# A two-lane attention and mixture-of-experts kernel: first stack copies on two queues, one mixture tile's sum on GpSimd, identity turns and a projection moved

### What is the reference?

```python
x = x + attn_a(layernorm(x), Wq, Wk, Wv, Wo)      # 16 heads of 64, causal; attn_a itself returns its input + out @ Wo
x = x + ffn(layernorm(x), Wg, bg, We, be)         # 8 experts, top 2
x = x + attn_b(layernorm(x), ...)                 # 16 heads of 8, scores * exp(-alpha * |i - j|), biases bq, bk, bv, bo
x = x + ffn(layernorm(x), Wg, bg, We, be)         # the same weights again

def ffn(x, Wg, bg, We, be):
    gate = softmax(x @ Wg + bg)
    topk_vals, topk_idx = top_k(gate, 2)
    gate_sparse = one_hot_sum(topk_vals, topk_idx)
    gate_sparse = gate_sparse / sum(gate_sparse, axis=-1)
    y = einsum('bsi,eoi->bseo', x, We) + be
    return einsum('bseo,bse->bso', y, gate_sparse)
```

### What was edited?

1. A lane's first quad is issued by two engines: ScalarE issues the last 2 (lane 0) or 4 (lane 1) of its 8 DMAs, SyncE the others. Later quads stay with SyncE.
2. In the last mixture of both lanes GpSimd sums the scaled products of tile 2 by halving and adds the residual; TensorE sums tile 3 alone, and the biases of tile 2 move to the plain bias matmuls. VectorE's last additions become three a lane.
3. In both mixtures ScalarE scales two products before it copies the transposed gates, and the bias matmuls come one slot later.
4. Between lane 0's and lane 1's turned heads TensorE does 16 identity transposes (`HEAD_TURNS`); the 40 of the head of B become 24.
5. Lane 0's projection of attention B comes in slot 4 of its tail, with its turned heads, no longer in slot 6.
6. In the head of B lane 0 normalises in slot 1 (was 3), the first split of queries comes in slot 7 (was 8), the padding of the values on GpSimd goes ahead of the inverse deviation and waits for the end of the lane's mixture, and GpSimd's `second_input` moves from the head to slot 4 of the tail.

```diff
+POOL_TILE = MIX_TILES
+POOL_SUMS = [[False, False], [True, True]]
+POOL_STEPS = 4
+PROJECT_B_AT = [4, 6]
-CLOCK_TURNS = 40
+CLOCK_TURNS = 24
+HEAD_TURNS = 16
+NORMALISE_B_AT = [1, 3]
+STACKS = [(r, pair) for r in range(REPS) for pair in range(2)]
+STACKS_BY_ACT = [2, 4]
+STACK_ACT_AT = [10, 8]

+def summed_products(stage, l):
+    return [n for n in range(MIXED_PRODUCTS, len(PRODUCTS)) if not (POOL_SUMS[stage][l] and PRODUCTS[n][0] == POOL_TILE)]
...
@@ SyncE, stack
-                for r in range(REPS):
-                    for pair in range(2):
...
+                for r, pair in STACKS[:-STACKS_BY_ACT[l]] if g == 0 else STACKS:
+                    stack_rows(sp, l, g, r, pair)
...
@@ GpSimd
+            def sum_tile(l, stage):
+
+                n, width = PRODUCTS.index((POOL_TILE, 0)), SEQ
+                pool.wait_ge(experts_kept[l], nth(stage, len(PRODUCTS), n + 2))
+                scaled, more = heads_a[l][:, n, :], heads_a[l][:, n + 1, :]
+                for step in range(POOL_STEPS - 1):
+                    if step:
+                        pool.wait_ge(pool_step[l], pool_steps(l, stage, step))
+                    nc.gpsimd.tensor_tensor(scaled[:, 0:width], scaled[:, 0:width], more, ALU.add).then_inc(pool_step[l], 1)
+                    width //= 2
+                    more = scaled[:, width:2 * width]
+                pool.wait_ge(pool_step[l], pool_steps(l, stage, POOL_STEPS - 1))
+                nc.gpsimd.tensor_tensor(stream[l][:, POOL_TILE, :], resid[l][:, POOL_TILE, :], scaled[:, 0:P], ALU.add).then_inc(pool_step[l], 1)
...
             def pad_values(l):
+                pool.wait_ge(mixed[l], 3)
...
             def head_b(l, k):
+                if k == 0:
+                    pad_values(l)
                 if k == 1:
                     inverse_deviation(l, B, 0)
-                    pad_values(l)
-                if k == 5:
+
+            def tail_b(l, k):
+                if k == 4:
                     second_input(l)
...
+                if k == SCALE_AT[B] + 2 and POOL_SUMS[B][l]:
+                    sum_tile(l, B)
...
@@ ScalarE
+            def stack_first_quad(l):
+
+                act.wait_ge(halves_ready[l], 2)
+                act.wait_ge(keys_zeroed[l], 1)
+                for r, pair in STACKS[-STACKS_BY_ACT[l]:]:
+                    stack_rows(act, l, 0, r, pair)
...
-                if k == SCALE_AT[stage]:
-                    transposed_gates(l, stage)
                 if 0 <= k - SCALE_AT[stage] < SCALED_PRODUCTS:
                     scale_product(l, stage, MIXED_PRODUCTS + k - SCALE_AT[stage])
+                if k == SCALE_AT[stage] + 1:
+                    transposed_gates(l, stage)
...
+                if k == STACK_ACT_AT[l]:
+                    stack_first_quad(l)
...
@@ VectorE, finish_mix
-                for src, tiles in ((stream, slice(0, MIX_TILES)), (resid, slice(MIX_TILES, TILES))):
+                from_pool = POOL_SUMS[stage][l]
+                for src, tiles in ((stream, slice(0, POOL_TILE)), (stream if from_pool else resid, slice(POOL_TILE, POOL_TILE + 1)),
+                                   (resid, slice(POOL_TILE + 1, TILES))):
+                    if tiles.start == POOL_TILE and from_pool:
+                        dve.wait_ge(pool_step[l], pool_steps(l, stage, POOL_STEPS))
...
@@ VectorE, head_b
-                if k == 3:
+                if k == NORMALISE_B_AT[l]:
                     normalise(l, B, 0, stream[l])
+                if k == 7:
+                    split_b(l, 0)
                 if k == 8:
-                    split_b(l, 0)
                     split_b(l, 1)
...
@@ TensorE
-                for i in range(MIX_TILES):
+                for i in range(POOL_TILE + POOL_SUMS[stage][l]):
                     nc.tensor.matmul(O[l][:, P * i:P * i + P], gates_t[l][:, :], be_sb[:, i, :], start=True, stop=True)
...
             def turn_heads_b(l):
-                pe.wait_ge(hb_ready[l], QUADS)
                 pe.wait_ge(decayed[1 - l], UNITS)
                 pe.wait_ge(ptb_ready[1 - l], UNITS)
+                if l == LANES[-1]:
+                    pe.wait_ge(decayed[l], UNITS)
+                    keep_clock(R[l][0], HEAD_TURNS)
+                pe.wait_ge(hb_ready[l], QUADS)
...
-                if k == SCALE_AT[stage] + 1:
+                if k == SCALE_AT[stage] + 2:
                     expert_biases(l, stage)
-                if 0 <= k - SCALE_AT[stage] - 2 < SCALED_PRODUCTS:
+                if MIXED_PRODUCTS + k - SCALE_AT[stage] - 2 in summed_products(stage, l):
                     sum_scaled(l, stage, MIXED_PRODUCTS + k - SCALE_AT[stage] - 2)
...
             def tail_b(l, k):
-                if k == 6:
+                if k == PROJECT_B_AT[l]:
                     project_b(l)
```

More of the change, by code:

```diff
@@ L229, in hybrid_kernel @@
         experts_done, experts_kept, mix_step, mixed = sems("experts_done"), sems("experts_kept"), sems("mix_step"), sems("mixed")
+        pool_step = sems("pool_step")
         x_used, va_psum, va_ready = sems("x_used"), sems("va_psum"), sems("va_ready")
@@ L253, in load_half, with stack_rows @@
             eng.dma_start(pairs[:, rows, :], w.rearrange("(a p) d -> p a d", p=P)[:, rows, :]).then_inc(l_fused[half], 16)
+        def stack_rows(eng, l, g, r, pair):
+            first, k_place, q_half, k_half = 2 * r + pair, QUADS + 2 + 2 * (g % 2) + pair, r // 2, 2 + r % 2
+            feats = slice(ROW * g + 2 * HD * pair, ROW * g + 2 * HD * pair + 2 * HD)
+            eng.dma_start(parts[l][first:P:HD, g:k_place + 1:k_place - g, :].bitcast(f32),
+                          qk_parts[l][feats, q_half:k_half + 1:k_half - q_half, :]).then_inc(stacked[l][g], 16)
         block = ctx.enter_context(nc.Block())
@@ L262, in nth, with summed_until, pool_steps @@
             return stage * per + k
+        def summed_until(l, stage):
+            return sum(len(summed_products(s, l)) for s in range(stage + 1))
+        def pool_steps(l, stage, k):
+            return POOL_STEPS * sum(POOL_SUMS[s][l] for s in range(stage)) + k
         def hold(eng, passed):
@@ L386, in _ @@
             for l in LANES:
-                sp.wait_ge(mixed[l], 2 + 1)
+                sp.wait_ge(mixed[l], 3 + 1)
                 sp.dma_start(out_v[l, :, 0:2, :], stream[l][:, 0:2, :]).then_inc(stored[l], 16)
-                sp.wait_ge(mixed[l], 2 + 2)
+                sp.wait_ge(mixed[l], 3 + 3)
                 sp.dma_start(out_v[l, :, 2:4, :], stream[l][:, 2:4, :]).then_inc(stored[l], 16)
@@ L468, in tail_a @@
                     inverse_deviation(l, A, 1)
+                if k == SCALE_AT[A] + 2 and POOL_SUMS[A][l]:
+                    sum_tile(l, A)
             def head_b(l, k):
+                if k == 0:
+                    pad_values(l)
                 if k == 1:
                     inverse_deviation(l, B, 0)
-                    pad_values(l)
-                if k == 5:
+            def tail_b(l, k):
+                if k == 4:
                     second_input(l)
-            def tail_b(l, k):
                 if k == NORM_AT[B] + 1:
                     inverse_deviation(l, B, 1)
+                if k == SCALE_AT[B] + 2 and POOL_SUMS[B][l]:
+                    sum_tile(l, B)
             def round_weights(raw, hi):
@@ L840, in finish_mix @@
             def finish_mix(l, stage):
-                dve.wait_ge(summed[l], nth(stage, SCALED_PRODUCTS, SCALED_PRODUCTS))
+                dve.wait_ge(summed[l], summed_until(l, stage))
                 dve.wait_ge(mix_step[l], nth(stage, MIXED, MIXED))
-                for src, tiles in ((stream, slice(0, MIX_TILES)), (resid, slice(MIX_TILES, TILES))):
+                from_pool = POOL_SUMS[stage][l]
[3 more added lines that the diff above has]
+                        dve.wait_ge(pool_step[l], pool_steps(l, stage, POOL_STEPS))
                     nc.vector.tensor_tensor(stream[l][:, tiles, :], src[l][:, tiles, :], O[l][:, :].rearrange("p (i d) -> p i d", d=DIM)[:, tiles, :],
@@ L1006, in head_b @@
                 if k == 0:
-                    dve.wait_ge(mixed[l], 2)
+                    dve.wait_ge(mixed[l], 3)
                     deviations(l, B, 0, stream[l])
-                if k == 3:
+                if k == NORMALISE_B_AT[l]:
                     normalise(l, B, 0, stream[l])
+                if k == 7:
+                    split_b(l, 0)
                 if k == 8:
-                    split_b(l, 0)
                     split_b(l, 1)
@@ L1125, in value_b, with keep_clock @@
                 mm.then_inc(vb_psum[l], 1)
-            def keep_clock():
-                for k in range(CLOCK_TURNS):
-                    nc.tensor.transpose(duo[2][:, 0, P * (k % TILES):P * (k % TILES) + P], ident[:, :], ident[:, :])
+            def keep_clock(bank, turns):
+                for k in range(turns):
+                    nc.tensor.transpose(bank[:, P * (k % TILES):P * (k % TILES) + P], ident[:, :], ident[:, :])
             def project_part(l, c):
@@ L1399, in head_b @@
```

(2 more changed lines are left out.)

### Where does the old version spend its time?

One profiled execution on the slowest core, in us unless ns is written; L12 is line 12 of the kernel. 1 busy time (PEld: TensorE's weight loads), 2 busy tenths in 40 slices (PEclk: granted clock), 3 DMA queues, 4 the chain that ended last, 5 costly groups with the idle time before them and its releaser, 6 DMA issues.

```text
span 397.0 us, 10751 instructions; the slowest of 8 cores (391.8 to 397.0 us)
## 1 busy us (share of the span) xinstructions
PE 347.6 (88%) x3740; PEld 258.7 (65%) x3740; DVE 245.1 (62%) x997; ACT 259.8 (65%) x700; POOL 176.3 (44%) x285
## 2 busy tenths in 40 slices
PE   0587898899889988998999976999999999987996
PEld 0465765566556655675898945766666666656885
DVE  1776655555555555541268784787878787826584
ACT  1349998999999999995026530576657575751364
POOL 2515343533443344445010241898878797831100
PEclk9999899999999999999999999599999999998699
DMA  6810000000000000000000006524024000000001
GB/s 155 243 35 11 2 1 2 2 2 0 2 2 0 2 3 2 2 3 0 2 2 0 2 0 99 96 43 83 9 42 68 4 2 2 3 2 0 2 1 53
DMA packets 11365, 9.78 MB, mean 25 GB/s; under 512 B 2704, under 2 KB 8752, under 8 KB 11312
## 3 DMA queue, kind: packets, MB, share of 16 engines
q1 hardware_dynamic: 9968, 8.25, 10.4%
q10 hardware_dynamic: 1344, 0.85, 0.9%
HBM read 4.38 MB, written 0.52 MB: 12 GB/s over the span
## 4 chain that ended last, share of the span: by engine, by line
PE 67%; issue 10%; DVE 9%; ACT 5%; DMA 4%; SPq 3%; POOL 1%; DVEq 0%; ACTq 0%; POOLq 0%
PE R L1310 8%; PE O L1262 7%; PE O L1158 7%; PE R L1186 6%; PE R L1205 5%; PE O L1043 5%; PE R L1295 4%; PE O L1044 3%; PE O L1045 3%; DMA heads_a<-in 3%; PE R L1244 3%; PE R L1043 3%; SPq L381 2%; PE O L1083 2%; PE R L1044 2%
## 5 line engine op out<-in xcount | busy, mean ns | idle before, releaser
L433 POOL TENSOR_SCALAR units<-units,inverse_sum 128x128 f32<-128x128 f32 (+3 forms) x128 | 66.4, 532 | 97.1 <-DVE inverse_sum L861 96.9
L442 POOL TENSOR_SCALAR units<-units,max_b 128x512 f32<-128x512 f32 x128 | 86.6, 695 | 30.8 <-DVE max_b L949 30.5
L605 ACT ACTIVATE probs_t<-R 128x512 f32<-128x512 f32 x128 | 68.6, 614 | 45.3 <-PE R L1310 45.1
L872 DVE CUSTOM_DVE_ANT_0 units<-R,causal 128x128 f32<-128x128 f32 (+3 forms) x128 | 57.9, 486 | 61.0 <-issue 30.2
L565 ACT ACTIVATE units<-units,neg_max 128x128 f32<-128x128 f32 (+3 forms) x128 | 72.6, 574 | 5.5 <-DVE neg_max L872 5.5
L949 DVE CUSTOM_DVE_ANT_0 units<-R,decay 128x512 f32<-128x512 f32 x86 | 56.6, 687 | 17.9 <-issue 12.4
L1310 PE MATMUL R<-ident,units 64*128 64x64 f32 x1024 | 56.7, 232 | 1.3 <-POOL units L442 0.7
L552 ACT ACTIVATE probs_t<-R 128x128 f32<-128x128 f32 (+3 forms) x128 | 49.4, 444 | 5.8 <-PE R L1205 5.6
L1310 PEld LDWEIGHTS R<-ident,units 64*128 64x128 f32 x1024 | 49.3, 144 | 5.5 <-issue 2.1
L1186 PE MATMUL R<-parts 64*128 64x384 f32 (+3 forms) x384 | 49.2, 351 | 0.6 <-ACT probs_t L552 0.5
L1205 PE MATMUL R<-ident,units 64*128 64x64 f32 x640 | 33.9, 228 | 14.0 <-DVE neg_max L872 10.0
(11 more groups left out here) (144 smaller groups left out, 598.7 us busy)
## 6 DMA issues: line engine op xcount, KB each, us to landing
parts<-heads_a SPq DMA_DIRECT2D x64, 64.0 KB, 2.4
heads_a<-in SPq DMA_DIRECT2D x2, 512.0 KB, 10.7
tokens<-in SPq DMA_DIRECT2D x2, 256.0 KB, 6.7
probs_t<-in ACTq DMA_DIRECT2D x2, 256.0 KB, 7.2
probs_t<-in SPq DMA_DIRECT2D x2, 256.0 KB, 9.7
wo_sb<-in SPq DMA_DIRECT2D x1, 512.0 KB, 13.0
out<-tokens SPq DMA_DIRECT2D x4, 128.0 KB, 1.9
decay<-in SPq DMA_DIRECT2D x1, 448.0 KB, 7.2
```

Source lines behind the costliest of these rows:

```text
L433: nc.gpsimd.tensor_scalar(probs_a[l][:, m % P_SLOTS[A], 0:cols], probs_a[l][:, m % P_SLOTS[A], 0:cols], inverse_sum[l][:, m:m + 1], 1.0, A ...
L442: nc.gpsimd.tensor_scalar(logits_b[l][:, m % P_SLOTS[B], :], logits_b[l][:, m % P_SLOTS[B], :], -1.0, max_b[l][:, m:m + 1], ALU.mult, ALU. ...
L605: nc.scalar.activation(probs_tb[l][:, t // 2 % PT_SLOTS_B, :, P * (i % 2):P * (i % 2) + P].rearrange("p j (a c) -> p a j c", a=2), turned_ ...
L872: nc.vector.tensor_tensor_reduce(out=probs_a[l][:, n % P_SLOTS[A], 0:cols], in0=scores_bank(l, n)[:, 0:cols], in1=causal[:, SEQ - cols:SEQ ...
```

### How fast was the old version?

| what | value |
|---|---|
| time, median of 3 | 397.27 us (397.18 to 397.81) |
| profiled execution's own time | 398.77 us |
| span of its slowest core (core 2) | 397.0 us |
| spans of cores 0 to 7 | 392.0, 393.0, 397.0, 392.0, 392.0, 396.4, 391.8, 391.9 us |
| mean granted clock, cores 0 to 7 | 0.985, 0.983, 0.970, 0.973, 0.973, 0.970, 0.985, 0.981 |
| PE / DVE / ACT / POOL busy, core 2 | 347.6 / 245.1 / 259.8 / 176.3 us |
| chain that ended last | PE 67%, issue 10%, DVE 9%, ACT 5%, DMA 4%, SPq 3%, POOL 1% |

### What happened to the run time?

Change in run time: -1.5%.

The changed kernel takes 391.59 us (391.52 to 392.20) against 397.25 us before: 5.66 us less, ratio 0.9846 with an interval of 0.9827 to 0.9866. The forecast was 387.8 us with a range of 385.3 to 392.5 us.

A forecast was written before the change was run, and what follows sets the result against it. The prediction took one DMA queue before attention B's units and a core losing its clock in the last mixture as the bounds. Gains of 5.0 + 4.2 + 0.3 = 9.5 us gave 387.8 us, range 385.3 to 392.5 us.

The forecast's parts named there:

- 5.0 us for the copies and the order ahead of attention B's units: Before attention B's units: splitting copies over two queues and readying queries and keys earlier takes 5.0 us off the path.
- 4.2 us for TensorE's clock in the last mixture: Last mixture: if no core loses its clock after TensorE's 2.1 us wait, 4.7 us less 0.5 us is gained.
- 0.5 us for the identity turns: Last mixture, before lane 1's heads: the sixteen identity transposes overrun TensorE's wait and cost 0.5 us.
- 0.3 us for the mixture itself: Last mixture: ScalarE and TensorE save work, but GpSimd's additions hold up VectorE's twelve products on the path; gain 0.3 us.
- That the copies gate the units: Before attention B's units everything waits for SyncE's sixteen copies, about 0.6 us each, the last landing at 249.2 us.
- 3.6 us for six copies fewer on SyncE: Before attention B's units: ScalarE takes two and four copies, ten remain on SyncE's path, 3.6 us less.
- about 1 us for lane 1 by the order: Head of B: lane 0's queries and keys come about 2 us earlier, of which lane 1 gets about 1 us.
- That TensorE's two-microsecond wait costs the clock, and that filling it keeps it: Last mixture: a 2.1 us wait for lane 1's heads loses a core's clock; sixteen turns and earlier projection fill it.
- That the sixteen turns are needed for it: Last mixture: the sixteen turns, together with the earlier projection, fill TensorE's 2.1 us wait for lane 1's heads.
- That GpSimd's sum of a tile gives next to nothing because it stalls VectorE: Last mixture: TensorE saves half its sums, but GpSimd's two-input additions hold up VectorE's products; the mixture counts 0.3 us.
- The way to a slower kernel: Clock falls at the units' start and in the last mixture while GpSimd stalls VectorE: 398.5 us; slower given 0.02.
- its own second case, 392 us: The clock still falls on one core and the time is 392 us; called more likely than the slower case.

### Why was the prediction right in its direction and range, and too large by 3.8 us?

The forecast was 387.8 us, as the sum of 5.0 us for the copies and the order ahead of attention B's units, 4.2 us for TensorE's clock in the last mixture (4.7 us less 0.5 us for the identity turns), and 0.3 us for the mixture itself. The kernel went from 397.25 to 391.59 us.

The main cause of the gain is a shorter stretch before attention B's units. From lane 0's first addition of the first mixture to lane 1's first score in attention B the slowest core took 26.8 us before and 22.9 us after, 3.9 us less, and every core gained at least 2.7 us. Without the turns and the moved projection, so with hardly more than this, the change took the kernel from 398.42 to 395.01 us, 3.4 us less. Two causes share it. In the changed kernel with all copies put back on SyncE the stretch took 25.0 us, so the second queue is worth 2.1 us; with the second queue alone in the kernel before it took 24.7 us, 2.1 us again. The rest, 1.8 us, goes with the new order: lane 0's queries and keys were ready for the copies 12.7 us after the addition instead of 14.6 us.

The second cause is nearly as large: lane 0's projection, moved into TensorE's wait for lane 1's heads in the last mixture. With neither the turns nor the moved projection the kernel took 395.01 us, against 391.69 us with the projection moved and no turns. Most of these 3.3 us is the clock. Before, TensorE waited 2.1 us for lane 1's heads, and two of eight cores went to a granted clock of 0.57 on average from 362 to 374 us, near the lower of the two levels (1.2 GHz). Their last stretch, from the last turned unit of attention B to VectorE's last addition, took 39.8 us against 36.0 to 36.3 us on the others. After, all eight cores took 35.4 to 35.5 us. With neither turns nor moved projection the wait was 2.2 us again and seven cores fell for long.

Point by point:

- That the copies gate the units: right. The size, 5.0 us against 3.9 us: too large. Its own terms, 3.6 us for six copies fewer on SyncE and about 1 us for lane 1 by the order, make 4.6 us, not 5.0 us. The order did bring lane 0's queries and keys 1.9 us earlier, as forecast, and the split that took 1.64 us beside a GpSimd addition now took 0.69 us. The step that missed is that lane 1's would come about 1 us earlier too. They came at nearly the same time (17.1 us after lane 0's first addition on the slowest core, 17.3 us before): TensorE still began to turn lane 1's normalised tokens 10.9 us after the addition (11.0 us before). So the four copies of lane 1 on SyncE could not start until 241.3 us, however early SyncE had finished with lane 0, and the shorter queue gave 2.1 us, not 3.6 us.
- A cost that the forecast left out: the clock in the head of B. The new order makes TensorE wait 1.22 us there instead of 0.48 us, and four of eight cores lost their clock in it and brought lane 1's first score 0.6 to 0.9 us later than the others. The slowest core of the profile was not among them.
- That TensorE's two-microsecond wait costs the clock, and that filling it keeps it: right in the main, though three of eight cores came through the same 2.1 us unharmed. The last stretch of the slowest core fell from 39.8 to 35.4 us, 4.4 us, where 4.7 less 0.5 plus 0.3 us was forecast. That the sum fits is in part luck: the clock gave 3.7 us of it, and 0.7 us is a shorter path, for which the forecast had 0.3 us less the 0.5 us of the turns.
- That this is worth 4.2 us of the time: wrong, and this is the step that failed. It took the spans near 392.0 us of the undisturbed cores of one profile against its slowest, 397.0 us, for what is won without a fall. With the turns alone added to the kernel before, no core fell for long, and it took 396.72 us against 398.34 us: 1.6 us. There are two reasons. The profile was an unlucky one: it took 398.77 us, 1.5 us above the median. And the cores do not enter the stretch together: lane 0's first mixture addition starts at 221.3 to 224.2 us over the cores of the changed kernel, and at 220.8 to 224.7 us in the kernel before with turns. Once no core falls in the last mixture, the one that comes late sets the time. Part of that lateness is the clock again: in each of these two profiles the slowest core had fallen in attention A, near 178 us, which cost it 1.6 us, and in the profile that the forecast was read from no core had fallen there.
- That the sixteen turns are needed for it: not shown. Without them, with the projection moved, TensorE waited 0.96 us, all cores stayed at 1.00 in the last mixture, and the last stretch was 0.3 us shorter (0.5 us was forecast for the overrun). The moved projection does the work: it breaks TensorE's long wait up, and it shortens the path as well, by at most 1.3 us. The forecast counted it only as a filler of the wait.
- That GpSimd's sum of a tile gives next to nothing because it stalls VectorE: right. With the sum back on TensorE the kernel took 391.78 us and the last stretch 35.5 us against 35.4 us. VectorE's four products took 2.15 us beside GpSimd's additions and 1.13 us without, and in exchange VectorE waited 1.19 us for TensorE. The Trainium skill, SBUF — State Buffer, section "Who interferes with whom", has it that a VectorE instruction with two SBUF inputs contends with a GpSimd instruction that reads SBUF; these products and additions are such a pair, and by that rule the trace agrees.
- The way to a slower kernel began with a clock that falls at the start of attention B's units. It did fall there, on every core of both kernels (core 4 after: 0.50 from 247 to 250 us), and it took nothing from the gain: lane 1's first score to the last turned unit took 105.2 us before and 105.3 us after on the slowest cores.
- The chances fit the range badly. A gain of 1.5% is "same" if a change has to reach 2% to be called faster; the forecast gave that 0.02, though its own second case, 392 us, is a gain of 1.3%.

An estimate from the stretches adds up 3.9 us before the units, 0.7 us of path in the last stretch (36.1 to 35.4 us at full clock) and 1.6 us by the clock, less 0.1 us in the units: 6.1 us against 5.66 us measured. Its pieces come from different kernels and profiles, and the rest is within what the cores differ by ahead of the first mixture.

Left open: which cores fall. The same wait of about 2 us brought long falls to two cores in the profile before, to five with the two queues alone, and to seven with neither turns nor moved projection, and a long fall cost 3.7 to 3.8 us in the first two and 2.1 to 2.4 us in the third. That more falls explain why the two queues alone gave 1.0 us and not 2.1 us is argued from one profile, not shown. Nor was the changed kernel run beside the others on their chips; it is compared with them by its ratio.

### What carries over to other kernels?

Where the time is that of the slowest of many cores, the span of an undisturbed core is no estimate of the time without the disturbance: read when each core enters the stretch, add the stretch to the latest of them, and look at the clock ahead of the stretch too, since a core that comes late may have lost it there. An order that brings one lane forward can open a wait in front of the other: read the granted clock of every stretch that an edit touches, on every core. A queue can be halved only as far as its inputs arrive in time, so look at when the last copy could have started as well as at how many stand before it. Before dummy work is put into a wait, see whether real work from a little later fits: here a projection moved by two slots kept the clock and shortened the path, while the turns shortened nothing.

### What did the runs show of the hardware?

- A wait of TensorE of 2.1 to 2.2 us in front of lane 1's heads was followed by a long fall of the granted clock on two, five and seven of eight cores in three kernels (0.57 to 0.80 from 362 to 374 us), and by a short one on three, one and one more. Where that wait was 0.96 us or less, no core fell for long; two of the kernels had one core with a short fall later on (0.86 from 362 to 374 us; without GpSimd's sum 36.7 us in the last stretch instead of 35.5 us, with the turns alone 37.3 us instead of 36.1 us). Cores of one execution, with the same instructions and the same waits, differ in it.
- Shorter waits can be enough: in the head of B, waits of 1.22 and 0.78 us one behind the other went with a fall on four, four, four, three and none of eight cores in the five kernels with the new order, and waits of 0.48 and 0.78 us with none on the 24 cores of the three kernels with the old order.
- A fall near 178 us, in attention A, cost 1.6 us: 8 of the 64 profiled cores had it and took 30.4 to 30.5 us for a stretch in which the other 56 took 28.8 to 28.9 us.
- Copies of 64 KB issued by ScalarE took 0.65 to 0.71 us each to issue on average (1.30 us for two, 2.83 us for four), those of SyncE alone about 0.6 us. The four copies on each queue for lane 1 had landed 5.2 us after its queries and keys were ready, where in the kernel before the eight took 9.3 us, of which 2.5 us was SyncE's work for lane 0. The Trainium skill, DMA: Bandwidth & Descriptors, section "Issuing engines are not separate DMA queues", says that issuing from several engines saves only the time to initiate, and that this is usually small beside the transfer. Here sixteen copies were issued one after another for 9.7 us and the last was on its way for 2.3 us, so the issue time was the larger part, and the saving was 2.1 us.
- GpSimd's four additions for one tile took 3.00 us (three) and 0.45 us (the last), and VectorE's four products beside them 2.15 us instead of 1.13 us.
